# A fused GNN, expert and attention kernel: edge counts as logarithms inside one exponential, the last expert tiles placed by matmul, weights issued behind the first gather

## What was changed

- Attention: the counts enter as logarithms. ScalarE turns counts to floats and TensorE transposes them during the routing of the experts; ScalarE takes ln(count + 1e-19) of them, and VectorE sends the absent edges to a huge negative number. In attention VectorE forms the leaky sum (leaky) and subtracts it from the log count with the row's minimum in the same pass (masked); one exponential per tile goes straight to the transposes. The second exponential, the larger-of-two and GpSimd's product are gone. The score rows are evicted twice (slopes 1 and 0.2), hp is computed ahead of the tiles and evicted by ScalarE.
- Experts' end: of the 17 tiles the last two (PICKED) are no longer scattered. Their scaled rows are split in two parts (yh, yl) and placed by 20 matmuls with selection matrices; X is loaded back after the 15th scatter. The b2 term is added to X in the first tile, and the DRAM buffer is filled from X after that, in one store.
- Experts' start: the second slot's w2 moves ahead, and the loads of the third slot's weights and of the biases of experts 2 to 7 (5 MB) are issued after the first gather has landed.

```diff
+PICKED = 2
...
-        sp.dma_start(acc[c * P:(c + 1) * P, :], T.X[:, c, :]).then_inc(S.acc_in, 16)
...
     matrix1(1, 1)
+    sp.dma_start(T.b2[:, :], D.L0_ffn_b2).then_inc(S.b1r_out, 16)
     bias1(0, 2)
+    matrix2(1, 1)
+    sp.wait_ge(xg_in(S, 0), arrived(0))
     matrix1(2, 2)
-    matrix2(1, 1)
-    sp.dma_start(T.b2[:, :], D.L0_ffn_b2).then_inc(S.b1r_out, 16)
     bias1(2, EXPERTS)
     matrix2(2, 2)
+    sp.wait_ge(S.route, routed("b2b"))
+    sp.dma_start(acc[0:NP, :].rearrange("(c p) d -> p c d", p=P), T.X[:, :, :]).then_inc(S.acc_in, 16)
...
-    sp.wait_ge(S.scattered, 16 * MT)
+    sp.wait_ge(S.scattered, 16 * (MT - PICKED))
     sp.dma_start(T.X[:, :, :], acc[0:NP, :].rearrange("(c p) d -> p c d", p=P)).then_inc(S.x_in, 16)
...
-        if t:
+        if 0 < t <= MT - PICKED:
             scatter(t - 1)
-    scatter(MT - 1)
-    pool.wait_ge(S.scattered, 16 * MT)
-    nc.gpsimd.tensor_copy(T.Clast[:, :], T.Ci[:, CH - 1, :]).then_inc(S.c_last, 1)
-    for s in range(CH):
-        if s:
-            pool.wait_ge(S.C_built, s)
-        if s == CH - 1:
-            pool.wait_ge(S.c_last, 1)
-        nc.gpsimd.tensor_copy(T.C[:, s, :], T.Clast[:, :] if s == CH - 1 else T.Ci[:, s, :]).then_inc(S.C_built, 1)
+    pool.wait_ge(S.scattered, 16 * (MT - PICKED))
...
-        nc.gpsimd.tensor_tensor(T.pr[:, j % EM_RING, :], T.em[:, j % EM_RING, :], T.CT[:, j % CH, :], ALU.mult).then_inc(S.pr_ready, 1)
...
+    def counts_as_floats(c):
+        if c == 0:
+            act.wait_ge(S.c_step, TYPES - 1)
+            act.wait_ge(S.a_ready, 2 * CH * TYPES)
+        if c >= 2:
+            act.wait_ge(S.cf_done, c - 1)
+        A.activation(T.Cf[:, c % 2, :, :], T.Ci[:, :, c * P:(c + 1) * P], ACT.Copy).then_inc(S.cf_ready, 1)
+    def log_counts(c):
+        act.wait_ge(S.cf_done, c + 1)
+        o = 512 if c % 2 == 0 else 2048
+        A.activation(T.lnC[:, c, :], R.flat[:, o:o + NP], ACT.Ln, bias=T.tiny[:, 0:1]).then_inc(S.ln_ready, 1)
+    counts_as_floats(0)
+    counts_as_floats(1)
...
+    def scale_high(t):
+        act.wait_ge(S.y_done, t + 1)
+        A.activation(T.yh[:, t - (MT - PICKED), :], R.banks[:, 4 + t % 2, 0:DIM], ACT.Identity,
+                     scale=T.share[:, t:t + 1]).then_inc(S.yh_ready, 1)
+    log_counts(0)
+    counts_as_floats(2)
+    log_counts(1)
+    counts_as_floats(3)
     act.wait_ge(S.route, routed("gap"))
     A.activation(T.gp[:, 1, :], T.gp[:, 0, :], ACT.Exp).then_inc(S.route_act, 1)
+    log_counts(2)
+    counts_as_floats(4)
     high2(0)
+    log_counts(3)
+    log_counts(4)
...
-    scale(MT - 1)
-    for c in range(CH):
-        act.wait_ge(S.ct_done, c + 1)
-        if c == 0:
-            act.wait_ge(S.scattered, 16 * MT)
-        A.activation(T.CT[:, c, :], R.flat[:, 1024 * (1 + c % 2):1024 * (1 + c % 2) + NP], ACT.Copy).then_inc(S.ct_ready, 1)
-        if c == 2:
-            ln(1, 2)
+    scale_high(MT - 1)
+    ln(1, 2)
...
-        A.activation(T.es[:, h, :].rearrange("p (h n) -> p h n", h=2),
-                     R.banks[:, 2 * b:2 * b + 2, 0:HALF], ACT.Copy).then_inc(S.es_ready, 1)
+        for n, slope in enumerate((1.0, 0.2)):
+            A.activation(T.es[:, h, n, :].rearrange("p (h n) -> p h n", h=2),
+                         R.banks[:, 2 * b:2 * b + 2, 0:HALF], ACT.Copy, scale=slope).then_inc(S.es_ready, 1)
+    def take_hp():
+        for c in range(0, CH, 2):
+            n = min(2, CH - c)
+            act.wait_ge(S.hp_done, c + n)
+            A.activation(T.hp[:, c:c + n, :, 0:HD1], R.flat[:, 2048 + c * DIM:2048 + (c + n) * DIM]
+                         .rearrange("p (c h d) -> p c h d", c=n, h=HEADS1), ACT.Copy).then_inc(S.hp_ready, n)
...
+    take_hp()
     for j in range(HEADS1 * CH):
         h, c = divmod(j, CH)
-        act.wait_ge(S.bounds_ready, h + 1)
         act.wait_ge(S.mt_ready, j + 1)
-        if j >= EX_RING:
-            act.wait_ge(S.em_ready, j - EX_RING + 1)
-        for n, slope in enumerate((1.0, 0.2)):
-            ins = A.activation(T.ex[:, j % EX_RING, n, :], T.mt[:, j % (2 * CH), :], ACT.Exp,
-                               bias=T.ed2[:, n, c, h:h + 1], scale=slope)
-        ins.then_inc(S.ex_ready, 1)
+        if j >= EM_RING:
+            act.wait_ge(S.pT_done, j - EM_RING + 1)
+        A.activation(T.em[:, j % EM_RING, :], T.mt[:, j % MASK_RING, :], ACT.Exp, bias=T.nm[:, c, h:h + 1],
+                     scale=-1.0).then_inc(S.em_ready, 1)
...
-    keep_clock(WARM["scores"], 0)
+    def turn_counts(c):
+        pe.wait_ge(S.cf_ready, c + 1)
+        if c >= 2:
+            pe.wait_ge(S.ln_ready, c - 1)
+        o = 512 if c % 2 == 0 else 2048
+        for s in range(CH):
+            mm = nc.tensor.transpose(R.flat[:, o + s * P:o + (s + 1) * P], T.Cf[:, c % 2, s, :], T.ident[:, :])
+        mm.then_inc(S.cf_done, 1)
+    turn_counts(0)
+    turn_counts(1)
...
+    turn_counts(2)
+    turn_counts(3)
+    keep_clock(WARM["places"], 0)
...
-    keep_clock(WARM["slots"], 0)
+    turn_counts(4)
...
+        if t == 0:
+            pe.wait_ge(S.route_act, routed_act("combT"))
+            pe.wait_ge(S.b1r_out, 32)
+            pe.wait_ge(S.ln_ready, CH)
+            pe.wait_ge(S.route, routed("share"))
+            for c in range(CH):
+                o = 2048 + c * DIM if c < 4 else 3840
+                mm = nc.tensor.matmul(R.flat[:, o:o + DIM], T.combT[:, c * P:(c + 1) * P], T.b2[:, :], start=True, stop=True)
+            mm.then_inc(S.route_pe, 1)
...
+    for n in range(PICKED):
+        pe.wait_ge(S.sel_ready, CH * (n + 1))
+        for y, ready in ((T.yh, S.yh_ready), (T.yl, S.yl_ready)):
+            pe.wait_ge(ready, n + 1)
+            for c in range(CH):
+                o = c * DIM if c < 4 else 3584
+                mm = nc.tensor.matmul(R.flat[:, o:o + DIM], T.sel[:, n, c, :], y[:, n, :], start=(n == 0 and y is T.yh),
+                                      stop=(n == PICKED - 1 and y is T.yl), skip_group_check=True)
+    mm.then_inc(S.sel_done, 1)
...
+    def hp(c):
+        x = slice(c * P, (c + 1) * P)
+        for k in range(KD):
+            mm = mm3(R.flat[:, 2048 + c * DIM:2048 + (c + 1) * DIM], T.xTh[:, k, x], T.xTl[:, k, x],
+                     T.w3h[:, k, :], T.w3l[:, k, :], start=(k == 0), stop=(k == KD - 1))
+        mm.then_inc(S.hp_done, 1)
     source_scores(0)
-    source_scores(1)
     pe.wait_ge(S.adst_ready, 1 + HEADS1)
     for c in range(CH):
         for k in range(KD):
             mm = nc.tensor.matmul(R.flat[:, 3584 + c * HEADS1:3584 + (c + 1) * HEADS1], T.hpT[:, k, c * P:(c + 1) * P],
                                   T.adst_bd[:, k, :], start=(k == 0), stop=(k == KD - 1))
     mm.then_inc(S.ed_done, 1)
+    source_scores(1)
+    for c in range(CH):
+        hp(c)
...
-        pe.wait_ge(S.pr_ready, j + 1)
+        pe.wait_ge(S.em_ready, j + 1)
...
+    def finish_log(c):
+        dve.wait_ge(S.ln_ready, c + 1)
+        V.scalar_tensor_tensor(T.lnC[:, c, :], T.lnC[:, c, :], HUGE, T.lnC[:, c, :], ALU.mult, ALU.min).then_inc(S.lnc_ready, 1)
+    def select(n, c):
+        t = MT - PICKED + n
+        V.tensor_scalar(T.sel[:, n, c, :], T.iotaf[:, :], float(c * P), T.sidf[:, t:t + 1], ALU.add,
+                        ALU.is_equal).then_inc(S.sel_ready, 1)
+    def scale_low(t):
+        n = t - (MT - PICKED)
+        dve.wait_ge(S.yh_ready, n + 1)
+        V.scalar_tensor_tensor(T.yl[:, n, :], R.banks[:, 4 + t % 2, 0:DIM], T.share[:, t:t + 1], T.yh[:, n, :].bitcast(F32),
+                               ALU.mult, ALU.subtract).then_inc(S.yl_ready, 1)
...
+        if t == 0:
+            dve.wait_ge(S.route_pe, routed_pe("b2"))
+            V.tensor_tensor(T.X[:, 0:4, :].rearrange("p c d -> p (c d)"), T.X[:, 0:4, :].rearrange("p c d -> p (c d)"),
+                            R.flat[:, 2048:3072], ALU.add).then_inc(S.route, 1)
+            V.tensor_tensor(T.X[:, 4, :], T.X[:, 4, :], R.flat[:, 3840:3840 + DIM], ALU.add).then_inc(S.route, 1)
         if t and t + 1 < MT:
             low1(t + 1)
         hidden_low_rows(t)
         if t + 1 < MT:
             low2(t + 1)
+        if 2 <= t < 2 + CH:
+            finish_log(t - 2)
+        if 2 + CH <= t < 2 + CH + CH:
+            for n in range(PICKED):
+                select(n, t - 2 - CH)
+        if t >= MT - PICKED + 1:
+            scale_low(t - 1)
+    scale_low(MT - 1)
...
+    def leaky(n):
+        h, c = divmod(n, CH)
+        dve.wait_ge(S.es_ready, 2 * (h + 1))
+        if n >= LEAKY_RING:
+            dve.wait_ge(S.mt_ready, n - LEAKY_RING + 1)
+        V.scalar_tensor_tensor(T.lk[:, n % LEAKY_RING, :], T.es[:, h, 0, :], T.ed[:, c, h:h + 1], T.es[:, h, 1, :],
+                               ALU.add, ALU.max).then_inc(S.lk_ready, 1)
     def masked(n):
         h, c = divmod(n, CH)
-        dve.wait_ge(S.es_ready, h + 1)
-        dve.wait_ge(S.negm_ready, c + 1)
-        if n >= 2 * CH:
-            dve.wait_ge(S.ex_ready, n - 2 * CH + 1)
```

(197 more changed lines are left out.)

1 line of the change is left out of this document (removed).

## The program it belongs to

```python
# experts
topk_scores, topk_idx = top_k(x @ Wg + bg, 2)
combine = sum(softmax(topk_scores)[..., None] * one_hot(topk_idx, 8), axis=-2)
for e in range(8):
    y = relu(x @ W1[e].T + b1[e]) @ W2[e].T + b2[e]
    out = out + combine[:, e:e+1] * y
# graph attention; an edge (src, dst) may occur several times
hp = (h @ W).reshape(n, 4, 64)
e = leaky_relu(e_src[src] + e_dst[dst], 0.2)
ex = exp(e - segment_max(e, dst)[dst])
alpha = ex / (segment_sum(ex, dst)[dst] + 1e-16)
out = segment_sum(hp[src] * alpha[..., None], dst)
```

## Baseline

| what | value |
|---|---|
| median of three runs | 557.86 us (554.82 to 558.19) |
| profiled execution: its time, its span | 557.9 us, 556.2 us |
| busy: PE, DVE, ACT, POOL | 476.0, 388.7, 320.0, 120.0 us |
| 250 to 264 us (first gather): PE busy, granted clock, DMA | 8.04 of 14 us, 0.76, 388 GB/s |
| 264 to 384 us (expert tiles): PE busy, granted clock, DMA | 117.89 of 120 us, 1.00, 281 GB/s |
| 384 to 402 us (experts' end): PE busy, granted clock | 9.97 of 18 us, 0.72 |
| 420 to 470 us (attention tiles): PE, DVE, ACT, POOL busy, granted clock | 31.22, 48.07, 40.61, 34.33 of 50 us, 0.77 |
| 470 to 490 us (attention's end): PE busy, granted clock | 18.27 of 20 us, 0.87 |
| starts on the chain of waits: first score eviction (es), last eviction of a head's sums (oT) | 413.84, 487.39 us |

### Its profile

How to read it: one execution, slowest core, us unless ns; L and a number is a source line. 1 busy time by engine, 2 the same in 40 slices (tenths; PEclk the granted TensorE clock), 3 DMA queues, 4 the chain that set the end, 5 groups by cost and what they waited for, 6 DMA issues and landing times.

```text
span 556.2 us, 7646 instructions
## 1 busy us (share of the span) xinstructions
PE 476.0 (86%) x2571; PEld 366.4 (66%) x2571; DVE 388.7 (70%) x790; ACT 320.0 (58%) x617; POOL 120.0 (22%) x110
## 2 busy tenths in 40 slices
PE   0698999989889999985999999998575577989997
PEld 0465655556766788874788888886564344578866
DVE  7999999998445156664788877773349999255742
ACT  1577799998634666522666566661347778134220
POOL 6000000000100000002224444423404768600200
PEclk9999999999999999997999999999696688999999
DMA  7011200000010401069599999982800000000001
GB/s 234 1 38 39 76 2 1 1 1 3 2 41 0 154 29 39 20 236 387 170 329 336 323 330 332 329 260 23 224 3 2 0 1 1 1 1 1 1 0 47
DMA packets 38483, 55.88 MB, mean 100 GB/s; under 512 B 3693, under 2 KB 32650, under 8 KB 38186
## 3 DMA queue, kind: packets, MB, share of 16 engines
q1 hardware_dynamic: 34520, 50.26, 26.5%
q0 software_dynamic: 3264, 4.46, 4.3%
q10 hardware_dynamic: 658, 0.64, 0.4%
HBM read 51.00 MB, written 4.34 MB: 100 GB/s over the span
## 4 chain that ended last, share of the span: by engine, by line
PE 51%; DVE 18%; issue 8%; ACT 8%; DMA 7%; POOL 5%; DVEq 1%; SPq 1%; POOLq 0%; ACTq 0%
PE PS L1111 12%; PE PS L1033 4%; POOL pr L676 4%; PE PS L1035 4%; PE PS L1034 4%; PE PS L1281 4%; PE PS L1078 3%; PE PS L1396 3%; PE PS L1040 3%; ACT off L719 2%; DVE A L1632 2%; PE PS L1301 2%; PE PS L1271 2%; DVE ko L1625 2%; PE PS L1267 2%
## 5 line engine op out<-in xcount | busy, mean ns | idle before, releaser
L1111 PE MATMUL PS<-z,Ar 128*128 128x512 f32 x400 | 104.9, 407 | 1.7 <-ACT Ar L748 1.7
L1111 PEld LDWEIGHTS PS<-z,Ar 128*128 128x128 f32 x400 | 74.3, 188 | 19.1 <-ACT Ar L748 2.1
L748 ACT ACTIVATE Ar<-A 128x640 fp32r<-128x640 int16 x80 | 58.2, 732 | 19.1 <-PE PS L1111 14.8
L1632 DVE TENSOR_TENSOR A<-A,PS 128x480 f32 x81 | 52.5, 648 | 4.5 <-PE PS L1078 3.5
L1078 PE MATMUL PS<-ko,oh 128*128 128x480 f16 x162 | 47.2, 381 | 8.8 <-DVE ko L1625 4.8
L627 POOL DMA_INDIRECT xg<-rows,gidx x17 | 23.4, 1379 | 122.3 <-DVE sfill L1879 108.0
L1625 DVE TENSOR_SCALAR ko<-iota,eT 128x480 f16<-128x480 f16 x162 | 47.8, 336 | 0.0
L676 POOL TENSOR_TENSOR pr<-em,CT 128x640 f32<-128x640 f32 x20 | 39.4, 1979 | 38.1 <-DVE em L2006 36.8
L719 ACT ACTIVATE off<-iotap,eT 128x128 f16<-128x128 f16 x135 | 47.2, 388 | 0.0
L634 POOL DMA_INDIRECT acc<-ys,sidx x17 | 27.6, 1622 | 72.5 <-DMA acc<-ys,sidx 60.3
L1033 PE MATMUL PS<-wh,xTh 128*128 128x512 f32 x80 | 36.0, 450 | 5.2 <-DVE z L1670 3.8
(11 more groups left out here) (364 smaller groups left out, 1081.7 us busy)
## 6 DMA issues: line engine op xcount, KB each, us to landing
w1s0raw<-in_w1T SPq DMA_DIRECT2D x6, 1024.0 KB, 8.6
w2s0raw<-in_w2T SPq DMA_DIRECT2D x6, 1024.0 KB, 7.1
w1s1raw<-in_w1T SPq DMA_DIRECT2D x6, 1024.0 KB, 8.5
w2s1raw<-in_w2T SPq DMA_DIRECT2D x6, 1024.0 KB, 7.6
w1s2raw<-in_w1T SPq DMA_DIRECT2D x5, 1024.0 KB, 9.1
w2s2raw<-in_w2T SPq DMA_DIRECT2D x5, 1024.0 KB, 7.9
raw<-in_L_gnn_W SPq DMA_DIRECT2D x16, 256.0 KB, 3.7
b<-b1rows SPq DMA_DIRECT2D x1, 3072.0 KB, 16.0
```

What stands on the lines that cost most here:

```text
L748: A.activation(T.Ar[:, j % ARING, :, :], T.A[:, :, r, c * P:(c + 1) * P], ACT.Copy).then_inc(S.a_ready, 1)
L1111: mm = nc.tensor.matmul(R.banks[:, bank, :], T.Ar[:, j % ARING, s, :], T.z[:, s, r, :, :].rearrange("p a d -> p (a d)"), start=(r == 0 and ...
L1632: V.tensor_tensor(window, window, R.banks[:, b, 0:CH * KEYS].rearrange("p (c r d) -> p c r d", c=CH, r=TYPES), ALU.add).then_inc(S.added, 1)
```

## Measured

New time over old: 0.9753, so faster.

The changed kernel takes 543.42 us (median of four runs, 543.13 to 545.44) against 558.03 us before: ratio 0.9753, 95% interval 0.9719 to 0.9787. The forecast was 524 us, with 538 as its upper end. The profiled execution took 543.34 us, with a span of 541.6 us.

| mark (start, us) | before | after | difference |
|---|---|---|---|
| first gathered rows turned on TensorE | 259.35 | 255.09 | -4.3 |
| first tile's bias sum (hs) | 265.14 | 261.77 | -3.4 |
| fourth tile's bias sum | 284.33 | 291.16 | +6.8 |
| last (17th) tile's bias sum | 377.94 | 387.88 | +9.9 |
| last tile's rows scaled | 385.05 | 395.00 | +10.0 |

A forecast was written before the change was run, and what follows sets the result against it. The prediction took three stages to be bound each by a chain of waits, not by one busy engine. Experts' start, experts' end and attention summed as 557.9 - 3 - 11 - 20 = 523.9, so 524 us, range 514 to 538.

The forecast's parts named there:

- The experts' start: 3 us forecast: Experts' start: first gather lands in about 3 us instead of 8.36, part is given back; 3 us gained, routing logarithms mostly in idle time.
- the 5 us won: Experts' start: gain from the faster first gather, partly given back as waits for weights because the held-back 5 MB come later.
- The experts' end: 11 us forecast: Experts' end: two serial scatters, GpSimd conversions and 5.33 us of transposes go; matmuls, sum and exposed layer norm come; 11 us gained.
- ten of these matmuls behind the last tile: Experts' end: ten short matmuls behind the last tile, among the work replacing the scatters, conversions and transposes.
- Attention: 20 us forecast: Attention, first score eviction to last oT: without pr and with one exponential, 74 us falls to about 54, so 20 us go.
- The 40 us: Attention: some 32 us for 20 tiles on ScalarE and VectorE, and about 8 us of evictions, hp and normalising.
- 14 us for the start and the last head's matmuls: Attention: the start and the last head's matmuls, which bring the stage to about 54 us.
- The clock: Attention: TensorE, held up less, should keep a higher granted clock than 0.77; no separate gain in us was given.
- the 54 us forecast for the whole stage: Attention, first score eviction to last oT: about 54 us after the change, against 74 us before.

## Afterwards

### Why the prediction was wrong: 14.6 us gained instead of 34

**The main cause.** The gain is real at the experts' end (11.9 us) and in attention (12.6 us), and the forecast had missed that the expert tiles would give 13.3 us of it back. The change makes the store that fills the DRAM buffer from X wait for the b2 sum of the first tile, and GpSimd waits for this store ahead of its fourth gather, not only ahead of the first scatter that needs it. So the fourth gather was issued at 274.07 us, where 255.85 us is possible, and landed at 281.12 us. TensorE stood idle for 4.5 us and then ran at a granted clock of 0.50 for some 4 us, and the weight loads, which need slots that TensorE frees, fell to 27 GB/s for 6 us. With nothing changed but the place of that wait, the last tile's bias sum came 7.2 us sooner and the kernel took 539.13 us instead of 543.42. The stall has a second condition, the 5 MB of loads that the change holds back.

**The experts' start: 3 us forecast, 10 us lost.** That the first gather would get faster was right: at most 4.0 us from issue instead of 8.36, and 8.26 us again with the hold-back taken out. The step that failed came behind it: the forecast counted on waits for weights that would cost part of the 5 us won. Instead TensorE waited for the rows of the fourth gather, because of the order in which GpSimd's queue meets its waits. Taking out the hold-back alone gave 541.84 us, not told apart from 543.42, but in its trace, of its fastest execution, the stall is gone too: TensorE was busy for all of the 20 us from 264 to 284 us and the last bias sum came 6.0 us sooner. The weights held back take part in this way: in the changed kernel the store of 655 KB took 7.39 us and the fourth gather 7.05 us while the DMA engines carried 319 GB/s; without the hold-back they carried 219 GB/s there, and the fourth gather's rows were turned 3.7 us sooner. The Trainium skill says on its page "DMA: Bandwidth & Descriptors", section "Issuing engines are not separate DMA queues", that transfers started by different engines run on the same 16 DMA engines and interleave. The traces agree: a gather of the same 128 rows took 8.36 us beside the loads, and at most 4.0 us with part of them held back.

**The later tiles.** The forecast left out that a stall in these tiles also idles the loads. The loads set the pace here: 317 GB/s at a DMA share of 1.00 from 290 to 380 us. With the wait moved and half of each w2 left unloaded from the fourth tile on, a tile took 7.02 us instead of 7.36 and the kernel 533.34 us instead of 539.13. So the 3.4 us by which the first tile began sooner couldn't be kept: even with the wait moved the last bias sum came at 380.65 us, against 377.94 before. From the first to the last bias sum the tiles took 119.56 us there and 112.80 us before. Of these 6.8 us, 2.5 lie between the first two bias sums (8.07 us against 5.61), where TensorE now forms the b2 sum (2.42 us of products that stood behind the last tile before, beside the last scatters), and 1.7 lie behind the fifth bias sum (88.28 us against 86.60). The loads' later start is not most of it: with the hold-back out as well the tiles still took 118.58 us. The rest wasn't separated.

**The experts' end: 11 us forecast, 11.9 measured.** Placing two tiles by matmul and preparing the counts during the routing took the last serial scatters (one of 3.63 us), GpSimd's conversions and 5.33 us of transposes off the chain. 2.30 us of matmuls, 1.56 us of sums into X and a layer norm that had been hidden came in. The forecast had ten of these matmuls behind the last tile; all 20 stood there. This is read from the two traces; no run undid it alone.

**Attention: 20 us forecast, 12.6 measured.** That the stage gets shorter without pr and the second exponential was right, by the two traces; the exponential is at 828 ns as foreseen, and VectorE's two passes took 884 and 820 ns. The mis-sized term is the rest of the stage. The forecast had 40 us of work on ScalarE, or on VectorE beside it, and 14 us for the start and the last head's matmuls. The 40 us were enough: ScalarE was busy for 36.37 us and VectorE for 36.94. But the stretch took 60.20 us, so 23.8 us were left for the rest and not 14, and 20.6 us of ScalarE's idle time ended on TensorE: on scores, transposes and sums. TensorE's own work, which the change leaves as it is, wasn't in the sum. From the first score eviction to the last oT it was busy for 52.87 of 74.30 us before and for 50.04 of 60.20 us after. Ahead of the first exponential the scores and hp keep TensorE busy for all of 10.80 us at a granted clock of 0.68. Putting hp back among the tiles brought the first exponential 5.3 us closer to the third norm but lengthened the tiles by 4.4 us in the trace, and the kernel took 545.34 us, not told apart from 543.42: the work is moved, not saved. No run took work off TensorE in this stage, so that it sets the pace is read from the waits and not shown by a run.

**The clock.** The forecast hoped for more than 0.77, and the stage went from 0.79 to 0.89. With two idles of TensorE filled, the stretch from 403 to 411 us was granted 1.00 where the changed kernel had 0.79, yet the next one stayed at 0.68 and the kernel at 543.27 us. The filling may not have been the reason for the 1.00: with hp put back among the tiles the same code was granted 1.00 too, though TensorE was busy for 6.25 of 9.00 us only. What makes the clock fall there stays open.

### What to carry to other kernels

When an edit makes a transfer later, look up every wait on it, and at each what else stands behind that wait in the same engine's order: here gathers that had nothing to do with the store stood behind it. Where the loads are busy all the time, a stall that leaves them idle isn't made up behind it: here 4.5 us of waiting for rows made the last tile up to 7.2 us later. When the slowest engine of a pipeline is taken out, add up the work of each engine that stays, at the clock it had, not only of the next one in the chain: TensorE's 52.87 us of before came within 1.2 us of the 54 us forecast for the whole stage, which left next to nothing for its waits.

### What the runs showed of the hardware

The granted clock differed in the same code between kernels that differ only ahead of it: the stretch between the first score eviction and the first exponential ran at 0.68 in the changed kernel and at 0.59 with the store's wait moved, with TensorE busy for its whole length in both (10.80 and 12.40 us). From the third norm's evictions to the first exponential the second kernel's trace is 3.1 us longer: 1.6 us of that lie in this stretch and 1.4 us ahead of it, where the clock was lower too (0.71 against 0.84). That took back about 3 of the 7.2 us that it had won. A full clock just ahead of the stretch, 1.00 from 411 to 412.6 us with the idles filled, didn't keep it from 0.68.
